# Reordered score groups, keys and value bias in two attentions, and reordered products, mixes and gathers in the last layer of a four-layer kernel

### Which function is being tuned?

```python
# layer 2: s = 128, H = 256, 16 heads of 16
ln_out = layernorm(hidden, ln1_s, ln1_b)
q, k, v = split(ln_out @ w_qkv + b_qkv, 3)
x = hidden + merge(attention(q, k, v, ltor_mask)) @ w_ao + b_ao
q = layernorm(x, ln2_s, ln2_b) @ w_q + b_q
k, v = split(encoder @ w_kv + b_kv, 2)
x = x + merge(attention(q, k, v, cross_mask)) @ w_co + b_co
x = x + gelu(layernorm(x, ln3_s, ln3_b) @ w1 + b1) @ w2 + b2
# attention: softmax(scores / sqrt(16) * mask - 10000 * (1 - mask)) @ v

# layer 3: E = 256, 32 heads of 8
xa = ln(x); sx = shifted(xa) - xa
xxx = tanh((xa + sx * maa_x) @ maa_w1)           # 5 groups of 32 columns
xm = xa + sx * (maa_stack + xxx @ maa_w2)        # xk, xw, xv, xr, xg
w = exp(-exp(time_decay + tanh(xw @ td_w1) @ td_w2))
r, k, v, g = xr @ Wr.T, xk @ Wk.T, xv @ Wv.T, silu(xg @ Wg.T)
# per head: a = k_t v_t; out = r_t (u * a + s); s = a + w_t * s
x1 = x + groupnorm(out) * g @ Wo.T
# then a gated feed-forward layer on ln(x1)
```

### Which lines change?

- First attention: the values' bias is put into PSUM by a product with the identity ahead of the values' own product (in place of four fillers), and ScalarE writes the values straight to V2; GpSimd's two additions go, and its `wo_centred(1)` moves behind the first attention's context. Keys are made ahead of the first half of the queries, in other banks.
- Both attentions: group 3's scores lie beside group 2's, in banks 4 to 7, and are made right behind them; `masked(2)` waits for both. The residual's products and `ff_bias(1)` move, `turned(1)` comes later, and fillers change: 3 fewer ahead of the second attention's scores, 10 (first attention) ahead of group 3 gone, 5 become 12 (first) or 0 (second).
- Feed-forward: the product with DIAG comes one step earlier.
- Last layer: the second low-rank product (for the fifth mix, G) and its tanh move behind the mixes W, V, K and R; GpSimd's G mix waits for VectorE's three mixes; 7 fillers go ahead of the decay's product, 3 come ahead of the mixes.
- Gathers: fillers 8, 5, 2 become 4, 0, 0, the residual's product (X5D) moves ahead of the last two gathers, and 2 fillers become 1 behind.

```diff
--- before.py
+++ after.py
@@ -49,9 +49,10 @@
 LOWEST = -3.0e38
 EXP_ENDS = (3, 7, 11, 13, 15)
 VALUES_BEHIND = 1
-SCORES_AT = ((0, 0), (0, C), (4, 0), (0, 0))
-PT_BANK = (4, 5, 6, 7)
+SCORES_AT = ((0, 0), (0, C), (4, 0), (4, C))
+PT_BANK = (2, 5, 6, 7)
 TURN_BANK = (4, 2)
+K_BANK = (0, 7)
 AO_BANK, XT_BANK = 3, (1, 4)
 CX_BANK, RBT_BANK = (0, 2), (5, 6)
 MIX_K, MIX_W, MIX_V, MIX_R, MIX_G = range(NF)
@@ -66,7 +67,7 @@
 FIRST_ACT = dict(mt=1, th=2, at=3)
 FOLDED_MM = dict(query_bias=1, ff_bias=(2, 3), deviations=4)
 FB_OF = ((0, 1, 2, 3), (4, 5, 6, 7))
-FB_AT = ((0, 0), (2, N))
+FB_AT = ((0, 0), (0, N))
 FB_N = 64
 LN_TR = (1, (2, 3), (4, 5), 6, 7)
 CENTRED = dict(residual_self=1, wo_self=2, wo_cross=3, residual_cross=4)
@@ -468,8 +469,7 @@
             pool.wait_ge(row_means, 1)
             residual_centred(0, X2BC, X2B)
             wo_centred(0)
-            pool.wait_ge(ve_ready, 2)
-            values(0, "bv_self")
+            pool.wait_ge(ct_ready, 2)
             wo_centred(1)
             pool.wait_ge(res_copied, 1)
             g.tensor_tensor(X3B[:, :], XN[:, :], rv("b_co"), ALU.add).then_inc(res_ready, 1)
@@ -484,6 +484,8 @@
             pool.wait_ge(ln_act, 4)
             for i, f in enumerate((MIX_R, MIX_G)):
                 pool.wait_ge(mr_ready, 2 * i + 2)
+                if f == MIX_G:
+                    pool.wait_ge(mixed_wvk, 3)
                 step(g.tensor_tensor(XMX[:, f, :, :], XMX[:, f, :, :], SX[:, 0, :, :], ALU.mult))
                 g.tensor_tensor(XMX[:, f, :, :], XMX[:, f, :, :], LNT[:, 3, :, :], ALU.add).then_inc(mixed_rg, 1)
 
@@ -624,7 +626,8 @@
                     if a == 0 and h == VALUES_BEHIND:
                         act.wait_ge(ve_mm, 2)
                         act.wait_ge(v2_ready, 1)
-                        s.activation(VE[:, :], PS[:, 6, 0:N], ACT.Copy).then_inc(ve_ready, 1)
+                        s.activation(V2[:, 0, :, :].rearrange("p (j r) (q d) -> p j (r q) d", r=2, q=2)[:, :, 0:4:3, :],
+                                     PS[:, 6, 0:N].rearrange("p (j r d) -> p j r d", r=2, d=D2), ACT.Copy).then_inc(v2_ready, 1)
                 act.wait_ge(p_tr, 5 * a + 3)
                 s.activation(PT2[:, a, 8:12, :], quarter(PT_BANK[2]), ACT.Copy).then_inc(p_out_act, 1)
                 act.wait_ge(rr_ready, 2 * a + 2)
@@ -652,12 +655,13 @@
             act.wait_ge(late_in, 16 * LATE)
             act.wait_ge(tanh_mm, 1)
             s.activation(TX[:, :], PS[:, 0, 0:C], ACT.Tanh).then_inc(tanh_ready, 1)
-            act.wait_ge(tanh_mm, 2)
-            s.activation(TXB[:, :], PS[0:DM, 2, 0:C], ACT.Tanh).then_inc(tanh_ready, 1)
             for e in range(2):
                 last = s.activation(SELU[:, e, :], SEL[:, 0, :], ACT.Copy, scale=cv("u", e))
             last.then_inc(selu_ready, 1)
             for i, f in enumerate((MIX_R, MIX_G)):
+                if f == MIX_G:
+                    act.wait_ge(tanh_mm, 2)
+                    s.activation(TXB[:, :], PS[0:DM, 2, 0:C], ACT.Tanh).then_inc(tanh_ready, 1)
                 act.wait_ge(mix_mm, 4 + i)
                 for e in range(2):
                     s.activation(XMX[:, f, e, :], half(MIX_BANK[f], 0)[:, e, :], ACT.Identity,
@@ -892,14 +896,14 @@
                 if a == 0:
                     dve.wait_ge(bqs_ready, 1)
                     dve.wait_ge(fill_ready, 1)
-                queries(0)
                 if a == 0:
                     dve.wait_ge(ke_mm, 2)
-                    v.tensor_scalar(KT[:, 0, 0, :], half(6, 0)[:, 0, :], cv("bk_self"), None, ALU.add).then_inc(kt_dve, 1)
+                    v.tensor_scalar(KT[:, 0, 0, :], half(K_BANK[0], 0)[:, 0, :], cv("bk_self"), None, ALU.add).then_inc(kt_dve, 1)
+                queries(0)
                 queries(1)
 
                 def masked(k):
-                    dve.wait_ge(sc_mm, 4 * a + k + 1)
+                    dve.wait_ge(sc_mm, 4 * a + (1, 2, 4, 4)[k])
                     v.scalar_tensor_tensor(out=SM[:, a, 4 * k:4 * k + 4, :], in0=PS[:, SCORES_AT[k][0]:SCORES_AT[k][0] + G, SCORES_AT[k][1]:SCORES_AT[k][1] + C],
                                            scalar=RSD[:, 1:2] if a else float(D2) ** -0.5,
                                            in1=MASKS[:, a, :].unsqueeze(1).to_broadcast([P, 4, C]), op0=ALU.mult,
@@ -1340,7 +1344,14 @@
                 pe.wait_ge(ln_dve, i + 1)
 
             def attention(a):
-                ln_done(a)
+                if a == 0:
+                    pe.wait_ge(mid_in, 48)
+                    mm(PS[:, 6, 0:N], IDENT[:, :], rv("bv_self"), start=True, stop=False)
+                    pe.wait_ge(fb_ready, 1)
+                    pe.wait_ge(ln_act, 1)
+                    pe.wait_ge(ln_dve, 1)
+                else:
+                    ln_done(a)
                 def of_queries(e):
 
                     for c in range(2):
@@ -1356,14 +1367,14 @@
                 def of_keys(e):
 
                     for c in range(2):
-                        last = mm(half(6 + e, 0)[:, e, :], block_of(weight(1, c), e), LNT[:, 0, c, :], start=(c == 0),
+                        last = mm(half(K_BANK[e], 0)[:, e, :], block_of(weight(1, c), e), LNT[:, 0, c, :], start=(c == 0),
                                   stop=(c == 1))
                     last.then_inc(ke_mm, 1)
 
-                of_queries(0)
                 if a == 0:
                     of_keys(0)
-                else:
+                of_queries(0)
+                if a == 1:
                     pe.wait_ge(lq_ready, 1)
                     pe.wait_ge(ln_hat, 2)
                     query_bias(0)
@@ -1373,9 +1384,8 @@
 
                 def of_values(c):
 
-                    return mm(PS[:, 6, 0:N], LNT[:, 0, c, :], weight(2, c), start=(c == 0), stop=(c == 1))
-
-                keep_warm((0, 3)[a], 0)
+                    return mm(PS[:, 6, 0:N], LNT[:, 0, c, :], weight(2, c), start=False, stop=(c == 1))
+
                 for t in range(4):
                     if t == 0:
                         pe.wait_ge(*((res_copied, 1) if a else (lq_ready, 1)))
@@ -1389,15 +1399,9 @@
                         pe.wait_ge(qt_dve, 2 * a + 2)
                         pe.wait_ge(kt_ready, 2)
                         keep_warm((5, 9)[a], bank)
-                    if t == 3:
-                        pe.wait_ge(sc_masked, 4 * a + 2)
-                        if a == 1:
-                            ff_bias(1)
-                        else:
-                            keep_warm(10, bank)
                     for g in (0, 1, 3, 2):
                         if a == 0 and t == 2 and g == 2:
-                            pe.wait_ge(ve_ready, 2)
+                            pe.wait_ge(v2_ready, 2)
                         last = mm(PS[:, bank + g, o:o + C], QT[32 * g:32 * g + 32, a, t, :], KT[32 * g:32 * g + 32, a, t // 2, :],
                                   start=True, stop=True)
                     last.then_inc(sc_mm, 1)
@@ -1406,8 +1410,6 @@
                         of_values(0)
                     if a == 0 and t == 1:
                         of_values(1).then_inc(ve_mm, 1)
-                pe.wait_ge(sc_masked, 4 * a + 3)
-
                 def context(t):
 
                     if t == 0:
@@ -1432,18 +1434,21 @@
                         last = tr(PS[:, PT_BANK[k], g * C:(g + 1) * C], SM[:, a, 4 * k + g, :], IDENT[:, :])
                     last.then_inc(p_tr, 1)
 
-                turned(0, range(G), 1)
-                turned(1, range(G), 2)
-                keep_warm(5, 7)
-                pe.wait_ge(sc_masked, 4 * a + 4)
+                pe.wait_ge(sc_masked, 4 * a + 2)
+                if a == 1:
+                    ff_bias(1)
                 pe.wait_ge(*((biased, 1) if a == 0 else (res_ready, 1)))
                 mm(PS[:, AO_BANK, 0:N], IDENT[:, :], (X2B, X3B)[a][:, :], start=True, stop=False)
                 pe.wait_ge(centred_ready, CENTRED[("residual_self", "residual_cross")[a]])
                 mm(PS[:, XT_BANK[0], 0:C], block_of((X2BC, X3BC)[a], 0), IDENT[:, :], start=True, stop=False)
+                turned(0, range(G), 1)
+                keep_warm((12, 0)[a], 0)
+                pe.wait_ge(sc_masked, 4 * a + 4)
+                mm(PS[:, XT_BANK[1], 0:C], block_of((X2BC, X3BC)[a], 1), IDENT[:, :], start=True, stop=False)
+                turned(1, range(G), 2)
                 turned(2, range(G), 3)
                 turned(3, (0, 1), 4)
                 context(0)
-                mm(PS[:, XT_BANK[1], 0:C], block_of((X2BC, X3BC)[a], 1), IDENT[:, :], start=True, stop=False)
                 turned(3, (2, 3), 5)
                 pe.wait_ge(rr_ready, 2 * a + 1)
                 pe.wait_ge(p_out, 3 * a + 2)
@@ -1481,7 +1486,7 @@
             pe.wait_ge(w1_in, 16)
             pe.wait_ge(p_out, 6)
             for o in range(FF // P):
-                if o == 2:
+                if o == 1:
                     pe.wait_ge(ln_hat, 3)
                     mm(PS[:, 2, 0:C], ONESF[:, :], DIAG[:, 1, :], start=True, stop=True).then_inc(folded_mm, 1)
```

(23 more changed lines are left out.)

### Where does the old version spend its time?

The page is one execution under the profiler, slowest core; times in us unless marked ns, Lnnn a source line. Parts: engine busy times, 40 slices in busy tenths (PEclk is TensorE's granted clock), DMA queues, the critical chain, the costliest instruction groups (busy, mean ns, idle before and its releaser), DMA issues.

```text
span 114.6 us, 2602 instructions; the slowest of 8 cores (114.1 to 115.9 us)
## 1 busy us (share of the span) xinstructions
PE 107.0 (93%) x960; PEld 79.0 (69%) x960; DVE 76.2 (66%) x257; ACT 69.0 (60%) x197; POOL 31.8 (28%) x63
## 2 busy tenths in 40 slices
PE   6999989999999989999989999999799999999690
PEld 4856535554358977877858968998587998567480
DVE  5165779988276659995689965522648699753822
ACT  1311476888866796997929969783574526051550
POOL 4010535323750780900491000000009048000000
PEclk9999999999999999999999999999999999999999
DMA  3769999989972100000000000000000000000001
GB/s 78 105 171 253 297 367 411 337 256 341 336 283 117 40 0 0 0 0 6 0 0 0 9 0 0 0 6 0 0 3 0 0 6 0 0 0 0 0 0 46
DMA packets 4094, 9.93 MB, mean 87 GB/s; under 512 B 1041, under 2 KB 2674, under 8 KB 3698
## 3 DMA queue, kind: packets, MB, share of 16 engines
q1 hardware_dynamic: 4072, 9.77, 27.4%
q10 hardware_dynamic: 10, 0.00, 0.0%
HBM read 9.64 MB, written 0.13 MB: 85 GB/s over the span
## 4 chain that ended last, share of the span: by engine, by line
PE 86%; DVE 5%; ACT 4%; issue 2%; DVEq 0%; POOL 0%; ACTq 0%; POOLq 0%
PE PS L1121 16%; PE PS L1237 4%; PE PS L1251 4%; PE PS L1432 3%; PE PS L1488 3%; PE PS L1316 3%; PE PS L1401 3%; PE PS L1538 3%; PE PS L1497 3%; PE PS L1109 2%; PE PS L1420 2%; PE PS L1209 2%; PE PS L1347 2%; PE PS L1459 2%; PE PS L1532 2%
## 5 line engine op out<-in xcount | busy, mean ns | idle before, releaser
L1121 PE MATMUL PS<-FILLER 128*128 128x256 bf16 x190 | 28.7, 285 | 1.1 <-POOL FILLER L393 0.9
L1121 PEld LDWEIGHTS PS<-FILLER 128*128 128x128 bf16 x190 | 17.8, 102 | 7.3 <-issue 2.3
L620 ACT ACTIVATE AREA<-AREA,NMX 128x128 f32<-128x128 f32 x32 | 12.4, 390 | 2.4 <-DVE NMX L912 2.1
L775 DVE TENSOR_REDUCE NMX<-PS 128x2 f32<-128x512 f32 x16 | 10.3, 681 | 1.0 <-PE PS L1209 0.9
L553 ACT ACTIVATE AREA<-PS 128x512 f32<-128x512 f32 x16 | 9.0, 596 | 2.4 <-PE PS L1237 2.0
L912 DVE CUSTOM_DVE_ANT_0 AREA<-AREA,FILL 128x128 f32<-128x128 f32 x32 | 8.4, 317 | 0.3
L487 POOL TENSOR_TENSOR WORK<-WORK,SX 128x256 f32<-128x256 f32 x2 | 1.4, 723 | 24.9 <-ACT WORK L663 24.9
L620 ACT ACTIVATION_READ_ACCUMULATOR AREA<-AREA,NMX 128x1 f32 x32 | 6.0, 187 | 0.0
L1237 PE MATMUL PS<-QS,KS 64*128 64x256 bf16 x32 | 5.5, 272 | 0.2 <-ACT QS L547 0.2
L1209 PE MATMUL PS<-KS,QS 64*128 64x256 bf16 x32 | 5.0, 271 | 0.3 <-ACT QS L539 0.2
L1251 PE MATMUL PS<-AREA,VV 128*32 128x256 f32 x64 | 4.9, 390 | 0.0
(11 more groups left out here) (321 smaller groups left out, 256.8 us busy)
## 6 DMA issues: line engine op xcount, KB each, us to landing
W<-in_w_ff_dram SPq DMA_DIRECT2D x2, 1024.0 KB, 15.2
W<-in_w_dram SPq DMA_DIRECT2D x1, 2048.0 KB, 17.1
WH<-in_wh_dram SPq DMA_DIRECT2D x2, 768.0 KB, 10.1
SEL<-in_sel_dram SPq DMA_DIRECT2D x1, 704.0 KB, 16.6
row<-in_rows_dram SPq DMA_DIRECT2D x1, 640.0 KB, 10.0
WO<-in_wo_dram SPq DMA_DIRECT2D x1, 512.0 KB, 12.5
BITS<-in_bits_dram SPq DMA_DIRECT2D x2, 192.0 KB
fst<-in_first_dram SPq DMA_DIRECT2D x1, 256.0 KB, 2.9
```

The costliest lines, as they stand in the source:

```text
L620: last = s.activation(SM[:, a, h, :], SM[:, a, h, :], ACT.Exp, bias=NMX2[:, a, h:h + 1], scale=-1.0, accum_out=RS2[:, a, n:n + 1])
L775: v.tensor_reduce(NMX[:, :, h], pair(h % 3), AX.X, ALU.max, negate=True).then_inc(s_max, 1)
L1121: mm(pair(bank)[:, 0, :].rearrange("p (r n) -> p r n", r=2), FILLER[:, :], FILLER[:, :].unsqueeze(1).to_broadcast([P, 2, P]), start=True, ...
```

### How long did it take before?

| | |
|---|---|
| time, median of 3 runs | 117.71 us (117.52 to 118.13) |
| profiled execution, its own time | 117.9 us |
| profiled execution, span by core | 114.1 to 115.9 us; the chain and the rows below are of core 3, 115.9 us |
| page's span | 114.6 us |
| granted TensorE clock | 1.000 on six cores, 0.999 and 0.996 on two |
| PE busy | 107.0 us (93%), of it fillers 28.7 us (190 products) |
| DVE, ACT, POOL busy | 76.2, 69.0, 31.8 us |
| chain that ended last | PE 86%, DVE 5%, ACT 4%, issue 2% |

### What was expected?

It priced each stage by the engine that waits, with dependencies through VectorE and ScalarE behind TensorE's fillers and out-of-order work. Terms 0.45 + 0.2 + 0.6 + 0.9 = 2.15 us took 117.71 to about 115.6 us, range 114.8 to 116.9.

### Faster or slower?

Change in run time: -1.5%.

The changed kernel takes 116.19 us (median, 116.12 to 116.25); the kernel before, measured with it, 117.69 us. The ratio is 0.9845, with a 95% interval of 0.9813 to 0.9877: 1.5 us faster.

The account below looks back on a forecast made before the run.

Parts of the forecast that it names:

- Gathers: Last layer's gathers: eleven fillers go and the residual's product moves, VectorE's 0.76 us wait ends and VectorE then bounds; 0.9 us gained.
- Second attention: Three fillers ahead of first scores go, VectorE starts about 0.25 us earlier, its last copy's 0.37 us wait mostly goes; 0.45 us.
- First attention: Keys first cost VectorE about 0.1 us at the start, ScalarE's exponentials lose a small gap; 0.2 us net gained.
- Mixes: Last layer: mix products come about 0.5 us earlier, third mix's addition falls from 1.00 to 0.42 us, partly usable; 0.6 us.
- Feed-forward: Feed-forward step: gives nothing, because TensorE is full there.
- The rival of a clock that falls to half with fewer fillers: Recurrence or gathers: granted clock halves, some 2.5 us of real products take twice as long; 118.1 us, no separate chance given.
- The milder rival: GpSimd's moved centring or the decay's longer way eats half of the gain; 116.7 us, no separate chance given.

### Why was the prediction right on the time, and wrong on two of its steps?

The main cause of the gain is the gathers. In the kernel before, the second sum of heads on VectorE waited 0.76 us for products that stood in TensorE's stream behind fillers, and the products behind that sum waited for the residual's product. With the gathers alone put back as before, this part of the kernel took 1.10 us more (11.96 us from the recurrence's first product to the group variances, against 10.86); with only the 11 fillers put back it took 1.23 us more. The whole kernel took 116.94 and 117.02 us in these two, against 116.19. The attentions bring another 0.75 us, the mixes nothing, and the rest of the kernel is unchanged. The kernel went from 117.69 to 116.19 us (ratio 0.9845, 0.9813 to 0.9877).

The prediction said 2.15 us less, 115.6 us, from four terms. Against the stretches of the traces:

- **Gathers, 0.9 us predicted: measured 1.10.** It reasoned that fillers delay whatever waits behind them, and that VectorE would then be the bound. In the changed kernel the two sums run back to back (0.48 us for both) and TensorE waits 0.24 us for them. The second sum comes 0.84 us earlier, and the variances behind it another 0.26, as the residual's product no longer stands between. The mechanism was right, and the size a little low.
- **Second attention, 0.45 us predicted: measured 0.32** (0.30 ahead of its first masked scores, 0.02 in the rest). The 3 fillers ahead of the scores delayed VectorE's unbroken run of masks and maxima, as predicted. The other part failed: it counted VectorE's 0.37 us wait ahead of its last copy as time on the path. That wait is gone, the copy starts 0.37 us earlier, and nothing follows from it, because the next step, turning the sums, waits for VectorE's copy and reciprocals ahead of that one. The wait had slack behind it.
- **First attention, 0.2 us net predicted: measured 0.43** (0.49 less 0.06 for making the keys ahead of the queries). It named that cost and the small gap between the exponentials, but left out the tail: ScalarE's run is 0.26 us shorter, and from its end to the context's last product it is another 0.24 us shorter, in the stretch where the residual's product no longer stands ahead of the last turned scores. Two of VectorE's maxima took 0.54 us beside GpSimd's additions and 0.28 without them, and ScalarE's gap of 0.2 us stood right behind a maximum of VectorE (ready at 50.78 us, exponential at 50.82). That the additions made that gap is argued from the timelines; no run separated it.
- **Mixes, 0.6 us predicted: measured 0.06 lost.** This is the step that failed most. The start came 0.50 us earlier, exactly as read from the profile, and the third mix's addition fell from 1.00 to 0.42 us, so that VectorE had the K mix ready 1.07 us earlier, counted from the last layer's first statistics. But the start of a chain is not its end. The change paid for the early start by putting the second low-rank product, the wait for its tanh (0.36 us) and G's product ahead of the decay's product in TensorE's stream, and TensorE reached K's product 1.3 us after its input was ready. The 0.50 us came back as 0.56. The prediction saw that product standing there, and took 0.6 of the 0.50 + 0.58 us that VectorE's side would win; TensorE's side left nothing of it. In the kernel before, K's product had started 0.06 us behind its input: TensorE and VectorE were level, so a gain of VectorE alone had to end at TensorE, whose stream up to that product got no shorter. With the mixes alone put back as before, this part took 11.11 us instead of 11.17, so it brought nothing; the whole kernel took 115.92 us. With the second low-rank product and its tanh left out it was 0.71 us shorter, which shows what holds it. With the 5 fillers that stand there removed it was 0.37 us shorter, so even they are on the path.
- **Feed-forward, nothing predicted: 0.01 us.**
- **The rival of a clock that falls to half with fewer fillers** did not come: every core held a mean of 0.996 to 1.000 in the changed kernel, and in the run with 5 fillers fewer still.
- **The milder rival, that GpSimd's moved centring or the decay's longer way eats half of the gain (116.7 us),** was half right. The decay's longer way is what ate the mixes' term. The moved centring cost nothing that the rows show: it ran between the attentions, and GpSimd's next operation still waited 0.31 us for ScalarE. At 116.19 us the kernel came out about as near to this rival as to the forecast.

So the time fell into the stated range partly by luck. Two terms were too large, by 0.66 and 0.13 us, and two too small, by 0.23 and 0.20 us, and these errors in part made up for each other.

The stretches and the start of the attentions sum to 1.84 - 0.06 = 1.78 us; the timed difference is 1.50. The first masked scores of the slowest core came 0.40 us later in the profile of the changed kernel than in that of the kernel before (44.74 and 44.34 us), and between 43.75 and 44.52 us in six other kernels, without regard to whether they had the old or the new attentions. The timed difference and the sum over stretches disagree by 0.28 us, which is less than that start varies. What sets that start was not tried.

On GpSimd and VectorE: in the kernel before, VectorE's addition of two SBUF operands took 1.00 us when GpSimd's multiplication started in the same moment, and 0.42 us otherwise. The Trainium skill, "SBUF — State Buffer", section "SBUF: two separate sides", says that a VectorE operation with two SBUF inputs and a GpSimd operation that reads SBUF take the same port pair in turn, each for its whole length. The trace agrees in kind: both started at 88.62 us, GpSimd's took 0.72 us, and VectorE's ended 0.28 us behind it; in turn, at full length, they would have taken 0.72 + 0.42 = 1.14 us, and 1.00 was measured. With GpSimd waiting, VectorE's addition took 0.58 us less, and by the timelines the kernel gained nothing from it, as TensorE was the one behind.

### What carries over to other kernels?

Price a filler or a moved product by who waits for the instruction behind it in the same stream, and follow the saving to the next point where engines meet: here a start 0.50 us earlier ended 0.06 us later, and a wait of 0.37 us had no one behind it. When work is moved out of the way of one chain, ask at once which chain it now stands in, with the time when that chain's input is ready. Lengths between milestones in the timelines of all cores repeat within some hundredths of a microsecond where whole times scatter by half a microsecond, so small parts of a change are judged by them.

### What did the runs show of the hardware?

Taking 5 fillers out of TensorE's stream, 0.43 + 0.32 = 0.75 us on the chain, brought only 0.37 us. By the rows, the fillers hid the loading of the next float32 weights: the load of the V product began at 87.92 us while the fillers ran to 88.19, and the group of four V products stood for 0.45 us on the chain with fillers ahead of it and 87.35 - 86.71 = 0.64 us without. K's product, behind the other two fillers, stood for 0.45 us too; twice 0.19 us make up the difference. These fillers ahead of float32 products therefore cost less than their own length. That isn't so everywhere: the 11 fillers among the gathers cost 1.23 us, 0.11 us each.

The mean load of 128 columns of weights took 102 ns in bfloat16 (the fillers) and 192 ns in float32 (the feed-forward products), in the kernel before. The Trainium skill, "TensorE: Matmul & The Clock Gate", section "LDWEIGHTS (loading the stationary operand)", gives the columns divided by 1.2 in nanoseconds, 107 ns for 128; the trace agrees for bfloat16 and measures 1.8 times that for these float32 loads (141 ns in the group of the turned scores), and there the measurement decides.
